# A two-layer graph network on one core: source numbers copied before the message, and the last two node steps of layer 0 in another order

## The diff under test

In layer 1 the copy of the source numbers and that of the columns for the shares are two functions now, with a semaphore each. The source numbers are copied once the gathers of the step's second half have landed, before VectorE waits for the filters and makes the message; the other columns are copied where both were before. Ahead of the loop both steps' source numbers are copied first. In layer 0 the last but one node step begins one set earlier, its transposed rows are copied out one set later after the transposes, and the product with `W_in` and its copy come another set later than those. In every node step the denominators' small matmuls (one column each) are all issued before the transposes, and no longer alternate with them.

```diff
-        update_at = {final_from(u) + 2: u for u in range(NODE_STEPS - 1)}
+        update_at = {final_from(u) + (1 if u in QUICK else 2): u for u in range(NODE_STEPS - 1)}
...
+                cols = [slice(u * (NB * P) + b * P, u * (NB * P) + (b + 1) * P) for b in range(NB)]
                 for b in range(NB):
-                    cols = slice(u * (NB * P) + b * P, u * (NB * P) + (b + 1) * P)
-                    nc.tensor.transpose(ps_step[:, b], acc[:, 0, cols], c["ident"][:])
-                    last = nc.tensor.matmul(ps_base[:, b:b + 1], acc[0:1, 1, cols], c["one"][0:1, :], start=True, stop=True)
+                    nc.tensor.matmul(ps_base[:, b:b + 1], acc[0:1, 1, cols[b]], c["one"][0:1, :], start=True, stop=True)
+                for b in range(NB):
+                    last = nc.tensor.transpose(ps_step[:, b], acc[:, 0, cols[b]], c["ident"][:])
                 last.then_inc(pe_updated, 1)
...
                     last = nc.tensor.transpose(ps_step[:, b], x1_step[:, b], c["ident"][:])
                 last.then_inc(pe_updated, 1)
-                yield
-                yield
+                for _ in range(3 if u in QUICK else 2):
+                    yield
...
                 act.dma_start(node_rows(x1, u, D), x1_step).then_inc(x1_stored, 16)
-                yield
+                for _ in range(2 if u in QUICK else 1):
+                    yield
                 act.wait_ge(pe_updated, 3 * u + 2)
...
-                yield
-                yield
+                for _ in range(3 if u in QUICK else 2):
+                    yield
                 act.wait_ge(pe_updated, 3 * u + 3)
...
-            def take(step, q):
-
-                nc.vector.tensor_copy(out_f[q][:], e["out_f"][:, :, bass.ds(step * TS, TS)])
+            def take_src(step, q):
+
                 nc.vector.tensor_copy(src_i[q][:], e["src_i"][:, bass.ds(step * TS, TS)]).then_inc(ids_ready, 1)
+
+            def take_out(step, q):
+
+                nc.vector.tensor_copy(out_f[q][:], e["out_f"][:, :, bass.ds(step * TS, TS)]).then_inc(outs_ready, 1)
...
                 if new_step is not None:
-                    dve.wait_ge(ids_ready, new_step + 1)
+                    dve.wait_ge(outs_ready, new_step + 1)
...
-            take(0, 0)
-            take(1, 1)
+            for q in range(2):
+                take_src(q, q)
+            for q in range(2):
+                take_out(q, q)
...
                     n, r = it * 4 + j, j // 2
-                    dve.wait_ge(filtered, n + 1)
+                    if not (j % 2):
+                        dve.wait_ge(filtered, n + 1)
                     dve.wait_ge(gathered[j], it * (16 * UNIT) + 16 * UNIT)
+                    if j % 2 and not end:
+                        take_src(it * 2 + r + 2, r)
+                    if j % 2:
+                        dve.wait_ge(filtered, n + 1)
                     reached(dve, summed, n - 1)
...
                     if j % 2 and not end:
                         dve.wait_ge(share_ready, n + 1)
-                        take(it * 2 + r + 2, r)
+                        take_out(it * 2 + r + 2, r)
```

More of the change, by code:

```diff
@@ L1390, in convolve @@
             sem(n) for n in ("ids_ready", "hid_done", "hid_ready", "filtered", "share_ready", "msg_ready", "summed", "added"))
+        outs_ready = sem("outs_ready")
         out_weights_in, x1_in, pe_finished, dve_finished, act_finished, stored, shifted = (
```

## What the kernel has to compute

```python
# layer 0 is called with edges (src, dst): it sums over src and gathers rows of dst
h = x @ kernel
logits = leaky_relu(concat([h[src], h[dst]]) @ kernel_attention, 0.2)
scores = exp(clip(logits, -2, 2))
alpha = scores / segment_sum(scores, src)[src]
x = layernorm(x + segment_sum(h[dst] * alpha[:, None], src))
# layer 1: gathers rows of src, sums over dst
C = 0.5 * (cos(edge_weight * pi / 10) + 1)
Wf = (tanh(edge_attr @ W_f1 + b_f1) @ W_f2 + b_f2) * C[:, None]
agg = segment_sum((x @ W_in)[src] * Wf, dst)
x = layernorm(x + tanh(agg @ W_out + b_out) @ W_lin + b_lin)
```

## Where the time went without the edit

| | |
|---|---|
| median of three runs | 8305.96 us |
| profiled execution | 8304.86 us, its span 8303.2 us |
| GpSimd (POOL) busy | 6131.7 us, 74% of the span |
| TensorE busy (PE) | 6418.7 us, 77% |
| VectorE (DVE), ScalarE (ACT) busy | 43%, 31% |
| gathers of layer 0 (L477) | 3224, 947 ns each, 3051.7 us, idle before them 1106.8 us |
| gathers of layer 1 (L1482) | 3224, 947 ns each, 3054.4 us, idle before them 1037.1 us |
| mean granted TensorE clock | 0.689 of full speed |

### Profiler output for the unedited kernel

One profiled execution on the slowest core, in us unless ns is written; L12 is line 12 of the kernel. 1 busy time (PEld: TensorE's weight loads), 2 busy tenths in 40 slices (PEclk: granted clock), 3 DMA queues, 4 the chain that ended last, 5 costly groups with the idle time before them and its releaser, 6 DMA issues. The chain is left out here.

```text
span 8303.2 us, 117907 instructions
## 1 busy us (share of the span) xinstructions
PE 6418.7 (77%) x32330; PEld 5412.8 (65%) x32330; DVE 3578.6 (43%) x10511; ACT 2563.4 (31%) x6546; POOL 6131.7 (74%) x6474
## 2 busy tenths in 40 slices
PE   4667777777777777888878878887888888888877
PEld 2667676776677767777766656665666666666655
DVE  7776555534555434333333333333333333333333
ACT  2554444434444434444421111111111111111111
POOL 3777777777777777777757777777777777777776
PEclk6555555555555555555578888888888888888888
DMA  4333333333333333333322232222222322322232
GB/s 115 71 71 69 63 63 63 63 63 62 63 63 63 63 63 73 81 78 81 83 74 77 82 84 81 82 82 84 82 82 83 84 80 83 84 81 80 84 84 75
DMA packets 481465, 631.67 MB, mean 76 GB/s; under 512 B 247111, under 2 KB 323534, under 8 KB 480348
## 3 DMA queue, kind: packets, MB, share of 16 engines
q0 software_dynamic: 206336, 427.94, 21.1%
q1 hardware_dynamic: 223408, 170.62, 8.9%
q10 hardware_dynamic: 51116, 25.89, 1.1%
HBM read 598.06 MB, written 25.90 MB: 75 GB/s over the span
## 5 line engine op out<-in xcount | busy, mean ns | idle before, releaser
L477 POOL DMA_INDIRECT at_rows_all<-hv,dst_i x3224 | 3051.7, 947 | 1106.8 <-issue 965.8
L1482 POOL DMA_INDIRECT co_h_src<-h,co_src_i x3224 | 3054.4, 947 | 1037.1 <-issue 1001.1
L837 PE MATMUL at_ps_agg<-at_shares_uw,at_rows_all 128*128 128x80 f32 x6448 | 1548.8, 419 | 993.1 <-DVE at_shares_uw L607 991.6
L837 PEld LDWEIGHTS at_ps_agg<-at_shares_uw,at_rows_all 128*128 128x128 f32 x6448 | 1397.4, 319 | 1133.6 <-DVE at_shares_uw L607 1115.9
L1547 DVE TENSOR_TENSOR co_msg<-co_ps_f,co_h_src 128x512 f32<-128x512 f32 x806 | 557.5, 692 | 2594.3 <-issue 1214.2
L1692 ACT ACTIVATE co_hid<-co_ps_hid,co_b_sb 128x512 f32<-128x512 f32 x806 | 553.9, 687 | 3365.6 <-PE co_ps_hid L1625 3365.4
L1648 PE MATMUL co_ps_agg<-co_share,co_msg 128*128 128x64 f32 x6448 | 957.0, 297 | 737.9 <-DVE co_msg L1547 737.0
L840 PE MATMUL at_ps_agg<-at_shares_uw,at_ones 128*128 128x80 f32 x6448 | 1492.2, 410 | 0.0
L950 ACT ACTIVATE at_ps_z<-at_shares_uw,at_rows_all 128x80 f32<-128x80 f32 x3224 | 871.1, 316 | 1975.8 <-DMA at_rows_all<-hv,dst_i 1752.8
L1633 PEld LDWEIGHTS co_ps_f<-co_w_sb,co_hid 128*128 128x128 f32 x6448 | 1163.1, 225 | 412.8 <-issue 355.3
L840 PEld LDWEIGHTS at_ps_agg<-at_shares_uw,at_ones 128*128 128x128 f32 x6448 | 1421.1, 323 | 0.0
(11 more groups left out here) (168 smaller groups left out, 3138.1 us busy)
## 6 DMA issues: line engine op xcount, KB each, us to landing
co_at<-in_attr SPq DMA_DIRECT2D x403, 256.0 KB
at_rows_all<-hv,dst_i POOLq DMA_INDIRECT x3224
co_h_src<-h,co_src_i POOLq DMA_INDIRECT x3224
at_shares_uw<-u_d SPq DMA_DIRECT2D x934, 40.0 KB, 2.9
hv<-at_rows_all ACTq DMA_DIRECT2D x14, 458.5 KB, 5.8
at_rows_all<-in_xT SPq DMA_DIRECT2D x14, 448.0 KB, 4.5
at_keys<-in_x SPq DMA_DIRECT2D x14, 448.0 KB
x<-at_sign_row ACTq DMA_DIRECT2D x14, 448.0 KB, 3.2
```

What stands on the lines that cost most here:

```text
L477: pool.indirect_dma_start(rows[j][:, t, :], None, hv[:, :], bass.IndirectOffsetOnAxis(e["dst_i"][:, n * UNIT + t:n * UNIT + t + 1], 0)).th ...
L837: nc.tensor.matmul(sums_of(n)[:, 0, t // each], rows[j][:, t, 0:D], share[q][:, t, :], start=t % each == 0, stop=t % each == each - 1)
L1482: pool.indirect_dma_start(h_src[q][:, t, :], None, h1[:, :], bass.IndirectOffsetOnAxis(src_i[q][:, t:t + 1], 0)).then_inc(gathered[2 * q + ...
```

## Expected

The prediction took GpSimd's issue of gathers as the bound. Savings of 7 us in layer 1, 2 and 1.7 us between the layers and 0.1 us at the first copy made about 11 us: 8295 us, likely 8286 to 8304.

## Timing with the edit

New time over old: 0.9984, so close to no change.

The changed kernel takes 8289.72 us (median of 16 runs, 8287.01 to 8294.22), the kernel before, timed beside it, 8302.45 us (median of 16 runs, 8292.41 to 8316.66). The ratio is 0.9984, 95% interval 0.9976 to 0.9991: 12.7 us or 0.16% faster. The profiled execution took 8287.66 us, its span is 8286.1 us.

A forecast was written before the change was run, and what follows sets the result against it.

The forecast's parts named there:

- Gathers set the time: Whole kernel: GpSimd issues 3224 gathers a layer, most 0.30 us after the one before; the change shortens none.
- the forecast gain of 11 us: Whole kernel: sum of the savings in layer 1, between the layers and at the first source copy, 0.13%.
- 7 us of 9.6 us of excess waits: Layer 1, GpSimd's waits on the source numbers: 9.6 us exceed the usual distance, 7 us of it saved.
- 80 waits: Layer 1: GpSimd's waits ended by the copy of the source numbers, 33.8 us in all, longest 2.4 us.
- The copy now 1.5 us earlier, while GpSimd still waits for the message: Layer 1: the copy precedes message and four shares, some 1.5 us earlier; GpSimd's message wait limits the saving to 7 us.
- 2 us for the last sets: Between the layers, behind layer 0's last gathers: later copies save at most 2.5 us, counted as 2 us.
- 1.7 us for the grouped matmuls: Last node step before layer 1: transposes and one-column matmuls, grouped, take about 4.8 us instead of 6.5, 1.7 us less.
- 0.1 us for the first copy: Ahead of layer 1's loop: the first copy of source numbers comes 0.1 us earlier.
- The way to a slower kernel: Layer 1, if messages set the pace: 0.08 us in each of 403 steps adds 32 us, 8338 us; chance 0.06.

The follow-up runs named there:

- four traces with the old order: Three traces of the unchanged kernel before and one of it with the part of layer 0 alone; layer 1 took 4047.5, 4038.4, 4045.2 and 4036.1 us.
- the three traces of the new order: The changed kernel, layer 1's part alone, and that with the copy behind the filters' wait; layer 1 took 4033.3, 4034.8 and 4032.4 us.
- the third trace of the kernel before: The kernel before, run again unchanged for another trace; execution of 8305.63 us.

## Review

### Why the prediction was right

**The main cause.** About two thirds of the 12.7 us come from layer 1, one third from the time between the layers. With the source numbers copied ahead of the message, layer 1 took 4033.5 us from first to last gather (mean of three traces), with the old order 4041.8 us (mean of four): 8.3 us. Between the layers the gap without a gather fell from 44.7 to 40.4 us (means of six and two traces): 4.3 us. Together 12.6 us. That this meets the 12.7 us so closely is luck: single traces of the old order differ by 11 us in layer 1, and the start ahead of the first gather, which the change does not touch, takes 149 to 158 us.

**Gathers set the time, and the change can only take waits away.** Right. A gather took 946 ns after; of the three traces of the kernel before one has 947 and two have 946. The usual distance stayed 0.30 us. The prediction of 8295 us started from a median of 8305.96 us in three runs; in 16 runs the kernel before took 8302.45 us. So the forecast gain of 11 us is the fairer measure, against 12.7 us measured.

**Layer 1, forecast as 7 us of 9.6 us of excess waits.** Right in kind and close in size, in part by luck. Long waits of GpSimd (over 0.33 us, counted beyond the usual 0.30) fell by 6.7 us, from 8.1 to 1.4 us on average. The other 1.6 us of the 8.3 us are no gain from waits: the gathers themselves took 3051.1 us on average before and 3049.3 after, mostly because of one trace of the kernel before with 3054.4 us.

What the forecast did not see is where the waits come from. It took 80 waits together; in truth 73 of them had the usual 0.30 us, and seven of 1.0 to 2.4 us carried all of the excess. Each stood behind a node step of layer 1, whose 14 matmuls held TensorE for 10 us, so that the filters and the message came late. With half of these matmuls taken out (the bias) and the copies left in the old order, TensorE was held for 3.3 us at most, and no long wait was left behind any node step. One of 1.95 us stayed at the third step of the layer, where the copy stood behind VectorE's clearing of the sums; that one too is gone with the new order.

Nor did it see that a node step costs a wait only where TensorE runs it at the lower of its two clocks. In four traces with the old order, the 23 node steps that took 9.81 us or more (granted clock 0.50 to 0.53) all have a long wait behind them, and the 29 of up to 9.34 us have none. Which node steps these are changes from execution to execution: long waits came to 11.0 us in the trace that the forecast read, and to 6.1, 11.1 and 4.3 us in the others. That the trace at hand gave a term near the average gain was luck.

**The copy now 1.5 us earlier, while GpSimd still waits for the message.** Both halves were right, and the second is why some waits remain. In one wait of the kernel before, of 2.42 us, the copy of the source numbers began at 5600.11 us, 1.57 us behind the start of the message (5598.54). But the message ended at 5599.23 and the copy at 5600.28: only these 1.05 us could be saved there. With the copy placed behind the wait for the filters, right before the message, layer 1 was as short (4032.4 us) as with the copy ahead of both waits (4034.8 us): the message gates the same gathers, so only the shares and copies between message and source numbers could be saved. The one wait left after the change is of that kind:

```profile
6152.76 0.69 DVE L1560 TENSOR_TENSOR co_msg<-co_ps_f,co_h_src 128x512 f32<-128x512 f32 x1 [7.93 <-PE co_ps_f L1646]
...
6154.26 0.94 POOL L1485 DMA_INDIRECT co_h_src<-h,co_src_i  x1 [1.36 <-DVE co_msg L1560]
```

**Between the layers, forecast as 2 us for the last sets, 1.7 us for the grouped matmuls and 0.1 us for the first copy.** Right, by traces of the kernel before and after. From the end of the last gather to the last addition of a window it took 15.64 us before (4190.45 to 4206.09) and 13.65 after (4191.49 to 4205.14): 2.0 us. From there to the denominators 6.60 against 4.92: 1.7 us. From the denominators to the first gather of layer 1 21.66 against 21.47: 0.2 us. With the part of layer 0 alone the gap was 40.8 us, with layer 0 left as it was 44.9.

**The way to a slower kernel, 0.08 us of copy before each of 403 messages.** It did not come. The message has time to spare: in the profiled execution of the changed kernel, the message that a step's first gather needs ended 7.3 us (median) before the gather ahead of that one did, and GpSimd's waits on it average 0.31 us, no more than the usual distance.

**What stays open.** Each part alone was timed too: 9.5 us less with that of layer 1, 7.1 us with that of layer 0, together more than the 12.7 us of both. Each of these has an interval of some 8 us on either side, so times could not divide the gain; the division rests on the traces. Why TensorE's clock is low at some node steps and not at others was not tried. Nor is the 2.07 us wait explained that stood at the same gather in two of the traces.

### What to carry to other kernels

Where one engine issues all the loads, look at its waits one by one along the timeline, not at their mean: a few long ones behind a rare piece of work can hold all of the excess. What releases the loads belongs ahead of all work that they don't need, but only up to the next gate on the same path; moving it further bought nothing here. Where such waits depend on the clock that a rare step happens to get, as here, one trace of a kernel can show twice the loss of another, so take several before sizing a gain of this kind. And check the releaser that a profile names against the code: the one long wait at the start of layer 1 was named after a message that the gather did not need.

### What the runs showed of the hardware

A gather that GpSimd had to hold back began a fixed time behind what released it. In the four traces of the old order 23 gathers in the loop waited for the source numbers, and each began 0.97 us after the end of the copy (one copy ended at 5600.28 us, the gather began at 5601.24). The five that waited for a message, in the three traces of the new order, began 0.80 to 0.81 us after its end (6153.45 and 6154.26 us). So a release can come too late though the gather ahead is still being issued: in the third trace of the kernel before, a copy ended at 4256.56 us, the gather ahead at 4257.09, and the next gather began at 4257.54, with 0.45 us of idle time ahead of it and not 0.30.

Alternating a matmul over one row with one over 128 rows cost more than the two kinds apart. In each of the first 13 node steps of layer 0 the seven transposes and the small matmuls took 6.45 us by turns and 4.83 us grouped, both at a granted clock of 0.50. In layer 1, also at 0.50, the seven products took 10.20 us with a bias matmul ahead of each and 3.30 us without; what the bias matmuls take by themselves was not measured.

TensorE ran a node step at the lower of its two clocks though it was busy without a pause. In the kernel before, ahead of the node step at 5584.04 us, in it and behind it (stretch, length, busy time with instructions, clock as a share of 2.4 GHz, DMA share, GB/s):

```profile
5574.00:5579.50 5.50, 4.53 (x33) 1.00 0.18 48
5579.60:5581.10 1.50, 0.00 (x0) 1.00 0.71 239
5584.04:5594.24 10.20, 10.20 (x30) 0.50 0.19 52
5594.30:5598.30 4.00, 4.00 (x15) 0.50 0.20 56
5599.00:5602.00 3.00, 3.00 (x24) 1.00 0.24 35
```

TensorE stood still from 5579.54 to 5582.14 us. The clock was full as this pause began and at half when it ended; it stayed there through the node step, and was full again at 5599.00. The Trainium skill, "TensorE: Matmul & The Clock Gate", section "What's actually happening", says that the lower clock is the default and that activity lifts it. The fall in a pause agrees with that; that the clock stayed low through 10.20 us in which the engine was busy for 10.20 is not explained by it, and why it did was not tried.
